# LayerNorm statistics of the first two graphs on ScalarE instead of VectorE

## What was changed

For graphs 0 and 1 the mean and the variance of both LayerNorms are made by ScalarE. It reads the 256 columns of the bank twice: one pass with the scale -1/256 and a row sum gives minus the mean, and a second pass squares the columns plus this bias, with a row sum again. The unused half of the bank takes the elementwise results. VectorE and GpSimd then take sums in place of means: the sign of the mean turns, and the variance is divided by 256 together with adding epsilon. Graphs 2 and 3 keep their bn_stats and bn_aggr on VectorE. The lists of steps of all four engines and the bank table are new over the whole length of the program.

```diff
+ACT_STATS = ((0, 0), (0, 1), (1, 0), (1, 1))
 BANK = {
...
+        inv_n = sb("inv_n", [P, 1], F32)
...
+        def sums_1(g, c):
+            n = sum((i, j) < (g, c) and (i, j) in ACT_STATS for i in range(G) for j in range(NC)) + 1
+            return (moments1_done, n) if (g, c) in ACT_STATS else (mv1_done, NC * g + c + 2 - n)
...
 # GpSimd, rstd1 (rstd2 alike)
-                pool.wait_ge(mv1_done, n)
-                nc.gpsimd.tensor_tensor(ve1[:, g, c:c + 1], mv1[:, g, c, 1:2], eps_c[:, 0:1], ALU.add).then_inc(ve1_done, 1)
+                pool.wait_ge(*sums_1(g, c))
+                if (g, c) in ACT_STATS:
+                    nc.gpsimd.tensor_scalar(ve1[:, g, c:c + 1], mv1[:, g, c, 1:2], inv_n[:, 0:1], eps_c[:, 0:1],
+                                            ALU.mult, ALU.add).then_inc(ve1_done, 1)
+                else:
+                    nc.gpsimd.tensor_tensor(ve1[:, g, c:c + 1], mv1[:, g, c, 1:2], eps_c[:, 0:1],
+                                            ALU.add).then_inc(ve1_done, 1)
...
 # TensorE, end of its list
-            f2_rows(3), r_open(0, 0), r_open(0, 1), transpose2(2), ffn_out(0, 0), ffn_out(0, 1), scores2(3), ffn_in(1)
-            attend_out(2), g_open(2), r_open(1, 0), r_open(1, 1), transpose2(3), ffn_out(1, 0), ffn_out(1, 1)
-            attend_out(3), ffn_in(2), g_open(3), r_open(2, 0), r_open(2, 1), r_open(3, 0), ffn_out(2, 0)
-            ffn_out(2, 1), ffn_in(3), r_open(3, 1), ffn_out(3, 0), ffn_out(3, 1)
...
+            attend_out(1), ffn_in(0), g_open(1), f2_rows(3), r_open(0, 0), r_open(0, 1), transpose2(2), ffn_out(0, 0)
+            ffn_out(0, 1), scores2(3), ffn_in(1), attend_out(2), r_open(1, 0), r_open(1, 1), ffn_out(1, 0)
+            transpose2(3), g_open(2), ffn_out(1, 1), r_open(2, 0), r_open(2, 1), attend_out(3), ffn_in(2), g_open(3)
+            ffn_out(2, 0), ffn_out(2, 1), ffn_in(3), r_open(3, 0), r_open(3, 1), ffn_out(3, 0), ffn_out(3, 1)
...
 # ScalarE
+            def moments(ps, mv, junk):
+                steps[0] += 1
+                nc.scalar.activation(junk, ps, ACT.Copy, scale=-1.0 / O, accum_out=mv[:, 0:1]).then_inc(minus_mean_done, 1)
+                act.wait_ge(minus_mean_done, steps[0])
+                return nc.scalar.activation(junk, ps, ACT.Square, bias=mv[:, 0:1], accum_out=mv[:, 1:2])
+
+            def stats1(g, c):
+                act.wait_ge(r_ready, NC * g + c + 1)
+                moments(bank[BANK["r", g, c]][:, 0:O], mv1[:, g, c, :], bank[BANK["r", g, c]][:, O:2 * O]).then_inc(moments1_done, 1)
+
+            def stats2(g, c):
+                act.wait_ge(ln1_done, NC * g + c + 1)
+                moments(bank[BANK["r", g, c]][:, 0:O], mv2[:, g, c, :], bank[BANK["r", g, c]][:, O:2 * O]).then_inc(moments2_done, 1)
...
 # ScalarE, end of its list
-            leaky2(3), g_hi(1), exps2(3), o_exp(2), norm2(3), o_neg(2), pt2_hi(3), o_hi(2), o_exp(3), o_neg(3)
-            g_hi(2), norm_out(0, 0), o_hi(3), g_hi(3), norm_out(0, 1), norm_out(1, 0), norm_out(1, 1), norm_out(2, 0)
+            o_neg(1), f2_twins(3, 0), f2_twins(3, 1), g_hi(0), f2_hi(3), o_hi(1), pt2_hi(2), stats1(0, 0), leaky2(3)
+            stats1(0, 1), g_hi(1), exps2(3), o_exp(2), norm2(3), o_neg(2), pt2_hi(3), o_hi(2), stats1(1, 0)
+            stats1(1, 1), o_exp(3), o_neg(3), g_hi(2), o_hi(3), stats2(0, 0), stats2(0, 1), stats2(1, 0)
+            norm_out(0, 0), g_hi(3), stats2(1, 1), norm_out(0, 1), norm_out(1, 0), norm_out(1, 1), norm_out(2, 0)
             norm_out(2, 1), norm_out(3, 0), norm_out(3, 1)
...
 # VectorE, in its functions
-                                               op0=ALU.subtract, op1=ALU.mult).then_inc(scaled, 1)
+                                               op0=ALU.add if (g, c) in ACT_STATS else ALU.subtract, op1=ALU.mult).then_inc(scaled, 1)
...
 # VectorE, end of its list: stats1, aggr1, stats2 and aggr2 of graphs 0 and 1 are gone
+            g_lo(0), f2_split(3), factors2(3), v_lo(3, 0), pt2_lo(2), scale1(0, 0), logits2(3), g_lo(1), recip2(3)
+            v_lo(3, 1), add_res(0, 0), o_elu(2), pt2_lo(3), scale1(0, 1), scale1(1, 0), add_res(0, 1), add_res(1, 0)
+            scale1(1, 1), o_elu(3), g_lo(2), add_res(1, 1), o_lo(3), stats1(2, 0), aggr1(2, 0), scale1(2, 0)
+            shift(0, 0), stats1(2, 1), add_res(2, 0), aggr1(2, 1), stats2(2, 0), scale1(2, 1), g_lo(3), aggr2(2, 0)
+            shift(0, 1), add_res(2, 1), stats2(2, 1), stats1(3, 0), shift(1, 0), aggr1(3, 0), shift(1, 1)
+            stats1(3, 1), scale1(3, 0), aggr1(3, 1), aggr2(2, 1), add_res(3, 0), scale1(3, 1), stats2(3, 0)
+            add_res(3, 1), aggr2(3, 0), shift(2, 0), stats2(3, 1), shift(2, 1), aggr2(3, 1), shift(3, 0), shift(3, 1)
```

More of the change, by code:

```diff
@@ L184, in gat_block @@
         xres_ready, ln1_done = sem("xres_ready"), sem("ln1_done")
+        minus_mean_done, moments1_done, moments2_done = (
+            sem(f"{s}") for s in ("minus_mean_done", "moments1_done", "moments2_done"))
         bn2_done, mv2_done, ve2_done, rs2_done, shift2_done, ln2_done, last_ln2 = (
@@ L211, in ln2_out, with sums_2 @@
             return (ln2_done, NC * g + c + 1) if g < G - 1 else (last_ln2, c + 1)
+        def sums_1(g, c):
+            n = sum((i, j) < (g, c) and (i, j) in ACT_STATS for i in range(G) for j in range(NC)) + 1
+            return (moments1_done, n) if (g, c) in ACT_STATS else (mv1_done, NC * g + c + 2 - n)
+        def sums_2(g, c):
+            n = sum((i, j) < (g, c) and (i, j) in ACT_STATS for i in range(G) for j in range(NC)) + 1
+            return (moments2_done, n) if (g, c) in ACT_STATS else (mv2_done, NC * g + c + 2 - n)
         def flat(t):
@@ L289, in _ @@
             nc.gpsimd.memset(eps_c[:, :], EPS)
+            nc.gpsimd.memset(inv_n[:, :], 1.0 / O)
             nc.gpsimd.memset(minus_half[:, :], -0.5).then_inc(consts_made, 1)
@@ L396, in rstd2 @@
                 n = NC * g + c + 1
-                pool.wait_ge(mv2_done, n)
-                nc.gpsimd.tensor_tensor(ve2[:, g, c:c + 1], mv2[:, g, c, 1:2], eps_c[:, 0:1], ALU.add).then_inc(ve2_done, 1)
+                pool.wait_ge(*sums_2(g, c))
+                if (g, c) in ACT_STATS:
+                    nc.gpsimd.tensor_scalar(ve2[:, g, c:c + 1], mv2[:, g, c, 1:2], inv_n[:, 0:1], eps_c[:, 0:1],
+                                            ALU.mult, ALU.add).then_inc(ve2_done, 1)
+                else:
+                    nc.gpsimd.tensor_tensor(ve2[:, g, c:c + 1], mv2[:, g, c, 1:2], eps_c[:, 0:1],
+                                            ALU.add).then_inc(ve2_done, 1)
                 pool.wait_ge(ve2_done, n)
@@ L401, in rstd2 @@
                                         ALU.pow).then_inc(rs2_done, 1)
[L403 to L411, removed]
+            wheads_lo(1), wheads_lo(2), wheads_lo(3), xt_lo(1), u_lo(), xt_lo(2), norm(0, 0), norm(0, 1), wout_lo(0)
+            norm(0, 2), wout_lo(1), xt_lo(3), norm(0, 3), norm(1, 0), bias_rows(0), residual(0), h_lo(0, 0)
+            bias_rows(1), norm(1, 1), wout_lo(2), norm(1, 2), wout_lo(3), h_lo(0, 1), norm(1, 3), h_lo(0, 2)
+            bias_rows(2), h_lo(0, 3), norm(2, 0), norm(2, 1), h_lo(1, 0), norm(2, 2), h_lo(1, 1), h_lo(1, 2)
+            norm(2, 3), w12_lo(0), norm(3, 0), h_lo(1, 3), h_lo(2, 0), norm(3, 1), norm(3, 2), residual(1), h_lo(2, 1)
+            norm(3, 3), norm2(0), h_lo(2, 2), h_lo(2, 3), w12_lo(1), h_lo(3, 0), h_lo(3, 1), norm2(1), h_lo(3, 2)
+            o_lo(0), residual(2), norm2(2), o_lo(1), rstd1(0, 0), rstd1(0, 1), o_lo(2), rstd1(1, 0), rstd1(1, 1)
+            residual(3), rstd2(0, 0), rstd1(2, 0), rstd2(0, 1), rstd1(2, 1), rstd2(1, 0), rstd2(1, 1), rstd2(2, 0)
+            rstd1(3, 0), rstd1(3, 1), rstd2(2, 1), rstd2(3, 0), rstd2(3, 1)
         @block.tensor
@@ L609, in _ @@
             pe.wait_ge(zeros_made, 1)
-            a_rows(0), a_rows(1), project_a(0, 0), project_b(0, 0), a_rows(2), a_rows(3), project_a(1, 0)
-            project_a(0, 1), project_a(1, 1), project(0, 0), project_a(2, 0), project_a(3, 0), project_b(1, 0)
-            project_b(2, 0), project_b(3, 0), project(0, 1), project_a(2, 1), project(0, 2), project_a(3, 1)
+            a_rows(0), a_rows(1), project_a(0, 0), a_rows(2), project_b(0, 0), project_a(1, 0), a_rows(3)
+            project_a(0, 1), project_a(1, 1), project(0, 0), project_a(2, 0), project_a(3, 0), project_a(2, 1)
@@ L613, in _ @@
+            project_b(1, 0), project_b(2, 0), project(0, 1), project_a(3, 1), project(0, 2), project_b(3, 0)
             project(0, 3), f_rows(0), project(1, 0), f_rows(1), scores(0, 0), scores(0, 1), scores(0, 2)
-            project(1, 1), scores(0, 3), f_rows(2), project(1, 2), project(1, 3), project(2, 0), transpose(0, 0)
-            scores(1, 0), scores(1, 1), project(2, 1), transpose(0, 1), scores(1, 2), attend(0, 0), project(2, 2)
-            scores(1, 3), transpose(0, 2), attend(0, 1), transpose(0, 3), attend(0, 2), f_rows(3), transpose(1, 0)
@@ L632, in _ @@
```

(111 more changed lines are left out.)

15 lines of the change are left out of this document (removed), and 32 rows, old and new, of the table BANK.

## The program it belongs to

```python
def block(x):                                    # x: [32, 256, 256]
    h = elu(gat_heads(x, adj, W_heads, a_heads))       # 4 heads: x @ W, masked softmax, attn @ (x @ W)
    out = elu(gat_heads(concat(h), adj, W_out, a_out)) # one head, 1024 -> 256
    ffn = maximum(out @ w1 + b1, 0.0) @ w2 + b2
    y = ffn + out
    mu, var = y.mean(-1), y.var(-1)
    return (y - mu) / sqrt(var + 1e-5) * ln_gamma + ln_beta

z = x + block(x)
result = (z - z.mean(-1)) / sqrt(z.var(-1) + 1e-5)
```

## Baseline

| | before |
|---|---|
| time, median of 3 runs | 131.03 us (130.98 to 140.87) |
| the profiled execution: its time | 130.93 us |
| the profiled execution: span of its slowest core, from first to last instruction | 129.1 us (cores: 127.0 to 129.1) |
| TensorE matmul, busy | 115.8 us (90%), 834 instructions |
| TensorE weight load, busy | 108.9 us (84%) |
| VectorE, busy | 104.0 us (81%), 340 instructions |
| ScalarE, busy | 101.1 us (78%), 251 instructions |
| GpSimd, busy | 82.7 us (64%), 108 instructions |
| mean granted TensorE clock, dies 0 and 1 | 0.987 and 0.982 |

### Its profile

One profiled execution on the slowest core, in us unless ns is written; L12 is line 12 of the kernel. 1 busy time (PEld: TensorE's weight loads), 2 busy tenths in 40 slices (PEclk: granted clock), 3 DMA queues, 4 the chain that ended last, 5 costly groups with the idle time before them and its releaser, 6 DMA issues.

```text
span 129.1 us, 2664 instructions; the slowest of 8 cores (127.0 to 129.1 us)
## 1 busy us (share of the span) xinstructions
PE 115.8 (90%) x834; PEld 108.9 (84%) x834; DVE 104.0 (81%) x340; ACT 101.1 (78%) x251; POOL 82.7 (64%) x108
## 2 busy tenths in 40 slices
PE   6699799999999999999999999999999997996300
PEld 6598598889997999999999999999999997986300
DVE  3879659999799777799849888749497998999950
ACT  4452679999999899999999999989939678344160
POOL 5446708678864999389499859944640641936760
PEclk9999999999999999999999999999999999999965
DMA  4998649300300000000000000000000000010315
GB/s 109 183 275 229 281 126 319 116 3 0 81 3 0 5 0 0 0 5 3 0 3 5 0 0 0 0 5 0 0 0 5 3 0 0 0 46 0 122 54 111
DMA packets 3650, 6.75 MB, mean 52 GB/s; under 512 B 418, under 2 KB 1458, under 8 KB 3508
## 3 DMA queue, kind: packets, MB, share of 16 engines
q1 hardware_dynamic: 3604, 6.56, 18.0%
q10 hardware_dynamic: 32, 0.02, 0.1%
HBM read 5.53 MB, written 1.05 MB: 51 GB/s over the span
## 4 chain that ended last, share of the span: by engine, by line
PE 79%; DVE 9%; ACT 4%; issue 3%; POOL 1%; POOLq 0%; DVEq 0%; ACTq 0%
PE bank L429 41%; PE bank L526 18%; PE bank L500 5%; PE bank L444 5%; PE bank L490 3%; DVE bn L1113 2%; PE bank L438 2%; PE bank L550 2%; DVE bank L1107 1%; DVE bank L1098 1%; DVE bn L1086 1%; DVE pt_hi L865 1%; ACT raw_a L811 1%; PE bank L591 1%; ACT raw_b L768 1%
## 5 line engine op out<-in xcount | busy, mean ns | idle before, releaser
L368 POOL TENSOR_TENSOR ht_lo<-elu_w,ht_hi 128x512 fp32r<-128x512 f32 x15 | 19.4, 1294 | 9.0 <-ACT ht_hi L639 9.0
L354 POOL TENSOR_TENSOR att<-att,inv 128x512 f32<-128x512 f32 x16 | 17.1, 1076 | 6.3 <-DVE inv L967 6.3
L429 PE MATMUL bank<-pt_hi,proj_hi 128*128 128x256 f32 x64 | 18.8, 294 | 0.0
L526 PE MATMUL bank<-wo_hi,ht_hi 128*128 128x256 f32 x64 | 18.6, 291 | 0.0
L526 PE MATMUL bank<-wo_hi,ht_lo 128*128 128x256 f32 x64 | 18.1, 282 | 0.0
L526 PE MATMUL bank<-wo_lo,ht_hi 128*128 128x256 f32 x64 | 18.1, 282 | 0.0
L429 PE MATMUL bank<-pt_lo,proj_hi 128*128 128x256 f32 x64 | 18.0, 282 | 0.0
L429 PE MATMUL bank<-pt_hi,proj_lo 128*128 128x256 f32 x64 | 18.0, 281 | 0.0
L707 ACT ACTIVATE att<-att,negmax 128x256 f32<-128x256 f32 x32 | 16.0, 512 | 0.0
L981 DVE SCALAR_TENSOR_TENSOR elu_w<-bank,elu_w 128x512 f32<-128x512 f32 x16 | 11.0, 686 | 3.5 <-ACT elu_w L731 3.3
L959 DVE CUSTOM_DVE_ANT_0 att<-bank,mask 128x256 f32<-128x256 f32 x32 | 12.1, 417 | 1.6 <-PE bank L500 0.8
(11 more groups left out here) (150 smaller groups left out, 400.3 us busy)
## 6 DMA issues: line engine op xcount, KB each, us to landing
x_buf<-in_x_t SPq DMA_DIRECT2D x4, 256.0 KB, 8.1
raw_a<-in_w_heads SPq DMA_DIRECT2D x4, 256.0 KB, 5.8
...
```

Source lines behind the costliest of these rows:

```text
L354: nc.gpsimd.tensor_tensor(att[:, s, :, :], att[:, s, :, :], inv[:, s, :].unsqueeze(2).broadcast_to([P, NC, N]), ALU.mult).then_inc(probs_d ...
L368: nc.gpsimd.tensor_tensor(flat(ht[1][:, s, :, :]), elu_w[:, (i - 1) % ELU_SLOTS, :], flat(ht[0][:, s, :, :]), ALU.subtract).then_inc(h_lo_ ...
L429: mm = nc.tensor.matmul(ps, lhs(a, i), rhs(b, i), start=(start and i == 0 and j == 0), stop=(last_stop and i == n - 1 and j == 2))
L526: mm = nc.tensor.matmul(ps[:, 0:O], ht[s][:, slot, oc, mc * P:(mc + 1) * P], wo[t][:, k, :], start=(k == 0 and j == 0), stop=(k == KC - 1 ...
```

## A guess before measuring

From 100 us on, TensorE and VectorE were taken to run close to full, TensorE's long wait not being for VectorE. Up to 1.1 us gained less 0.5 us lost gave 0.6 us: 130.4 us, range 128.7 to 132.2.

## Timing with the edit

New time over old: 1.0216, so slower.

| | before | after |
|---|---|---|
| time, median | 131.0 us (4 runs) | 133.73 us (132.7 to 134.2, 4 runs) |
| ratio to before | | 1.0216, 95% interval 1.0173 to 1.0259 |
| spans of the 8 cores, profiled execution | 127.0 to 129.1 us | 129.4 to 132.4 us |
| VectorE busy, slowest core | 104.0 us, x340 | 105.0 us, x324 |
| ScalarE busy, slowest core | 101.1 us, x251 | 109.1 us, x283 |

The kernel became slower, by about 2.7 us. The ratio leaves out one disturbed run of the kernel before. ScalarE got 8 us of work, as planned, but VectorE lost none of its busy time, though 16 of its instructions are gone.

What follows compares the result with a forecast made beforehand.

Steps and rivals of the forecast that it cites:

- is reordered too, with TensorE full from 20 to 100 us, which I count as zero: Rest of the kernel, outside the last stretch: its new order was taken to neither gain nor lose time, 0 us.
- The price of the ScalarE passes: Moved statistics on ScalarE: 16 passes with a row sum at 0.49 us each, about 8 us.
- seven of the eight pairs just fit ahead of the last hidden layer's ReLU: ScalarE from 100 us on: seven pairs of passes, 6.9 us, fit into 7.5 us free before that ReLU.
- VectorE was not what TensorE waited for at the end: From 100 us on: TensorE's one long wait, 1.1 us, is for a low half VectorE starts 0.03 us after ScalarE's high half.
- the forecast gain of up to 1.1 us: End of the kernel: a bias row group in TensorE's gap, about 0.25 us, and 0.7 us lost at 100-109 us, among others.
- the forecast delay of 0.5 us: Last graph: used-up waiting before the last ReLU and two pairs of passes in the softmax chain cost about 0.5 us.
- the late ReLU: Last hidden layer on ScalarE: seven pairs take 8.4 us against 7.5 us free, so its ReLU comes over 1 us late.
- the prediction's warning: End of the kernel: ScalarE passes cost 0.6 us each, delaying the last ReLU and softmax chain; about 132.8 us.
- the tail behind it is unchanged: Behind the last graph's first statistics, on the path that sets the end: no change in time.

## Looking back

### Why the prediction was wrong

**The main cause.** The forecast was 130.4 us, between 128.7 and 132.2. The kernel became 2.7 us slower (131.0 to 133.73 us), above all because the new order puts VectorE's cast of the feed-forward weights where those weights have not yet landed: VectorE waited 0.4 to 2.9 us for the DMA near 21 us, by core. With that one step back in its old place the kernel took 131.84 us, which gives back 1.9 us. With that one step moved early in the old kernel, it took 132.69 in place of 130.75 us. The two directions agree in size. In the old kernel the wait was shorter, 0.3 to 1.8 us on seven cores and none on one, and the rest came from the cast itself, which took up to 1.85 us in place of 0.68 where it ran beside an instruction of GpSimd.

**The step that failed.** The prediction added up the last 20 us of the program and said of the rest: it "is reordered too, with TensorE full from 20 to 100 us, which I count as zero". That step held the loss: 1.9 us from the cast's place and 0.8 to 1.1 us from the rest of the new order, while the moved statistics alone left the time where it was (130.89 against 130.75 us). A full TensorE says that the old order had hidden every wait, not that another order will. The diff showed the cast in its new place, and the old trace had what was needed to see the wait coming: the weights' transfer is issued at 13.8 us there (14.3 on one core) and takes 6.5 to 9.7 us to land, so it lands at 20.3 to 23.5 us by core, and the step behind which the cast now stands ends near 20 us. The order of VectorE's list made a wait on one transfer a wait for all that stood behind it. This agrees with the Trainium skill, page "Perfetto Trace Analysis", section "Tensor Engine Instruction (MATMUL, LD_WEIGHTS)", which says that VectorE, ScalarE and GpSimd work through their queue strictly in order: behind the waiting cast VectorE ran nothing for 2.92 us on the slowest core.

**Why the slowest core pays most.** The metric takes the slowest of eight cores, and the transfer lands on each at another time. In the changed kernel, where the wait was 0.4 us the last output write began at 125.2 us; where it was 2.3 and 2.9 us with a fallen TensorE clock, at 128.9 and 128.8. The clock's share is large: a core with a wait of 2.2 us and its clock whole from 20 to 30 us began at 126.7, 2.2 us before the one with a wait of 2.3 us and the fallen clock. On the two cores with the fallen clock TensorE had been idle for 1.5 and 1.9 us between 22 and 26 us before the clock fell to 0.50, after which 512-column matmuls followed one another at 0.42 in place of 0.23 us. The Trainium skill, page "TensorE: Matmul & The Clock Gate", section "What's actually happening", has the same two levels, 1.2 and 2.4 GHz, and the trace agrees.

**The rest of the new order.** With the cast late, 0.8 to 1.1 us remain. A kernel with the new order up to 100 us and the old end, with all statistics on VectorE, took 131.74 us against 131.01; one with the old order and the new end took 130.89 against 130.75. So this part, too, is the new order and not the statistics. The traces offer a reason, but no run isolated it, so it is not shown to be the cause. VectorE's `factors` steps (a tensor_scalar from SBUF to SBUF) cost more in the new order. The groups of VectorE, the kernel before and the one with the cast late, core 3 of each:

```profile
L944 DVE TENSOR_SCALAR R<-f_sp,row_h 128x256 fp32r<-128x256 f32 x16 | 6.8, 461 | 0.0
...
L1050 DVE TENSOR_TENSOR ht_lo<-elu_w,ht_hi 128x512 fp32r<-128x512 f32 x1 | 0.7, 669 | 0.0
```

```profile
L989 DVE TENSOR_SCALAR R<-f_sp,row_h 128x256 fp32r<-128x256 f32 x16 | 9.1, 604 | 0.0
...
L1095 DVE TENSOR_TENSOR ht_lo<-elu_w,ht_hi 128x512 fp32r<-128x512 f32 x1 | 1.6, 1594 | 0.7 <-ACT ht_hi L665 0.7
```

The same 16 instructions take 9.1 in place of 6.8 us, and the one `ht_lo` of VectorE 1.59 in place of 0.67 us. A single one of them, and what GpSimd did meanwhile, in the timelines of VectorE and of GpSimd with the cast late:

```profile
51.41 1.26 DVE L986 TENSOR_SCALAR L<-f_sp,row_w 128x256 fp32r<-128x256 f32 x1
52.59 0.40 DVE L989 TENSOR_SCALAR R<-f_sp,row_h 128x256 fp32r<-128x256 f32 x1
```

```profile
51.47 1.05 POOL L370 TENSOR_TENSOR att<-att,inv 128x512 f32<-128x512 f32 x1
```

The step takes 1.26 us and ends 0.15 us after GpSimd's instruction does; its neighbour, with GpSimd idle, takes 0.40 us. The Trainium skill, page "SBUF — State Buffer", section "Who interferes with whom", says that a tensor_scalar can use the pair of ports that VectorE shares with GpSimd, and that the engine that issues second then blocks until the first is done. The trace agrees with the blocking; which ports this step used no row shows. The longer steps, `factors` and `ht_lo` by 3.7 us together, are also why VectorE's busy time did not fall although 16 instructions left it: on core 3 it was 103.9 us before, 101.2 with only the statistics moved, and 107.4 with only the order new. Between 50 and 60 us the chain that ended last now runs through VectorE, where before it stayed on TensorE (with the cast late, core 3; start, us, what):

```profile
51.49 0.70 DVE L L986
...
52.59 0.40 DVE R L989
52.99 0.60 DVE elu_w L1026
...
57.84 1.66 DVE R L989 x2
59.50 0.61 DVE pt_lo L1018
```

**What held.** The price of the ScalarE passes (each reads the 256 columns once, with a row sum) did: 0.49 us was forecast for one. The timeline of ScalarE in the changed kernel, slowest core:

```profile
105.18 0.37 ACT L827 ACTIVATE bank<-bank 128x256 f32<-128x256 f32 x1
105.46 0.19 ACT L827 ACTIVATION_READ_ACCUMULATOR bank<-bank 128x1 f32 x1
105.69 0.45 ACT L829 ACTIVATE bank<-bank,mv 128x256 f32<-128x256 f32 x1
106.06 0.19 ACT L829 ACTIVATION_READ_ACCUMULATOR bank<-bank,mv 128x1 f32 x1
106.15 0.59 ACT L789 ACTIVATE bank<-bank 128x512 f32<-128x512 f32 x1
```

A pair takes 0.97 us from its start to the next instruction, 8 us in all, and ScalarE's busy time rose by 8.0 us. The prediction held that seven of the eight pairs just fit ahead of the last hidden layer's ReLU, and that VectorE was not what TensorE waited for at the end. Both were right. With the statistics moved and nothing else, the low half of that layer started at 116.5 to 116.7 us on the four cores that were not behind from early on, against 116.6 before, and the kernel stood still at a ratio of 0.9989 (0.9959 to 1.0018). So neither the forecast gain of up to 1.1 us nor the forecast delay of 0.5 us came. Nor did the late ReLU, by which the prediction's warning reached 132.8 us.

**What was missed at the end.** The prediction had "the tail behind it is unchanged". From the start of the last low half of the hidden layer to the start of the last output write, core 3 takes 7.0 us in the kernel before (116.6 to 123.6) and with the new order and the old end, and 7.6 us in the changed kernel, with the cast late, and with the old order and the new end: wherever the statistics are on ScalarE. The inverse roots pile up on GpSimd there, each about 0.79 us, or 0.96 us where the division by 256 rides along; with two of the roots made as one the stretch takes 7.3 us, so the pile-up holds a part of the 0.6 us, and the rest is not shown. The 0.6 us show in the trace of a core, but not in the kernel's time: with the old order and the new end it lies at most 0.2 us above the kernel before by its interval. The median span over the cores of all runs is 128.1 us there against 127.65. From the start of the last output write to the end of the core's span takes 3.0 to 4.3 us by core in these two kernels, more spread than the 0.6 us; why the slowest core does not show them stays open.
